# Router exponential at the second products, two top-k rounds at other places, first image ahead of the weight fold

## The diff under test

Three things move. The router's softmax is cut in two: the exponential becomes a step `exp`, run by ScalarE after the second first product of an expert (or directly ahead of `turnp`), and the rest becomes a step `prob` on VectorE, at the next attention step. In groups with four images to follow, the two top-k rounds that stood after step 10 of the first image go to the place ahead of step 2 (between the keys and the queries) and to the second image, behind step 8; three gaps change by 1 or 2. The first image is loaded and embedded ahead of the weight fold, W1 and W2 are loaded once the image has landed, and `scale_weights` runs behind the first normalisation.

```diff
-GAP = {1: 1, 2: 6, 3: 3, 4: 4, 5: 3, 6: 5, 7: 4, 8: 3, 9: 6, 10: 3, 11: 1, 12: 3}
+GAP = {1: 1, 2: 5, 3: 3, 4: 4, 5: 3, 6: 5, 7: 4, 8: 3, 9: 5, 10: 3, 11: 3, 12: 3}
...
-CALM = ({"mask": 3, 8: 1, 10: 2, 2: 1, "post": 1}, {"mask": ROUNDS})
+CALM = ({"mask": 3, 8: 1, 1: 1, 2: 1, "post": 1}, {"mask": 3, 8: ROUNDS})
...
-            put(GAP[1], ("attn", i + 1, 1))
+            put(GAP[1], ("attn", i + 1, 1), i, 1)
...
+def with_exponentials(steps):
+    merged, owed, ready = [], None, False
+    for step in steps:
+        if owed is not None and step == ("turnp", owed):
+            merged += ([("prob", owed)] if ready else [("exp", owed), ("prob", owed)])
+            owed, ready = None, False
+        merged.append(step)
+        if step[0] == "soft":
+            owed, ready = step[1], False
+        elif owed is not None and not ready and step[0] == "mm1" and step[2] == 1:
+            merged.append(("exp", owed))
+            ready = True
+        elif owed is not None and ready and step[0] == "attn":
+            merged.append(("prob", owed))
+            owed, ready = None, False
+    return merged
...
-    return steps
+    return with_exponentials(steps)
...
+                load_image(0)
                 sp.dma_start(cst[:, C_KD:C_ALL], const[:, C_KD:C_ALL]).then_inc(d_cst, 16)
-                load_image(0)
...
                     if p == 0:
+                        embed(i)
                         if i == 0:
                             fold_weights()
-                        embed(i)
...
+                    act.wait_ge(d_x, n_x)
                     for m in range(DH):
                         act.dma_start(aw32[:, RG + m, :, :], W1.rearrange("(h p) d -> p h d", h=DH)[:, :, P * m:P * (m + 1)])\
...
-                    elif step[0] == "soft":
+                    elif step[0] == "exp":
...
-                def scale_weights():
+                def take_folded():
...
+                def scale_weights():
...
+                def probabilities(g):
+                    n = SIZES[g]
                     dve.wait_ge(c_exp, g + 1)
...
-                scale_weights()
...
                         attention(*step[1:])
+                        if step == ("attn", 0, 0):
+                            take_folded()
                     elif step[0] == "norm1":
                         first_norm(step[1])
+                        if step[1] == 0:
+                            scale_weights()
...
+                    elif step[0] == "prob":
+                        probabilities(step[1])
```

## The program it belongs to

```python
# 32 images of 3x224x224, 32 texts of 128x256
h = patches(x) @ W_embed + b_embed + pos_embed          # 196 rows of 256
h = concatenate([h, txt], axis=1)                       # 324 rows of 256
# linear attention of 8 heads of 32 with per-head decay, group norm, gate and W2
h = h + attn(layernorm(h), Wq, Wk, Wv, W1, W2, gn_w, gn_b)
# expert choice: each of 8 experts takes its 81 best of the 324 rows of an image
z = layernorm(h)
probs = softmax(z @ gate_w.T)
g, m = top_k(probs.transpose(0, 2, 1), 81)
hid = gelu(z[m] @ w1[e])                                # 256 -> 1024
out = h + scatter_add(m, g * (hid @ w2[e]))
```

## Baseline

| what | value |
|---|---|
| median of 3 runs | 1994.72 us (1991.45 to 1996.81) |
| the profiled execution's own time | 1997.23 us |
| span in its profile | 1995.4 us |
| PE (TensorE matmul) | 1729.9 us, 87% |
| PEld (weight load) | 1336.9 us, 67% |
| DVE (VectorE) | 1322.5 us, 66% |
| ACT (ScalarE) | 810.5 us, 41% |
| POOL (GpSimd) | 768.0 us, 38% |
| granted TensorE clock, mean | 0.948 of full speed |

### Its profile

How to read it: one execution, slowest core, us unless ns; L and a number is a source line. 1 busy time by engine, 2 the same in 40 slices (tenths; PEclk the granted TensorE clock), 3 DMA queues, 4 the chain that set the end, 5 groups by cost and what they waited for, 6 DMA issues and landing times. The chain is left out here.

```text
span 1995.4 us, 38396 instructions
## 1 busy us (share of the span) xinstructions
PE 1729.9 (87%) x15238; PEld 1336.9 (67%) x15238; DVE 1322.5 (66%) x3275; ACT 810.5 (41%) x1502; POOL 768.0 (38%) x598
## 2 busy tenths in 40 slices
PE   4887786678989999999989998999899999889887
PEld 2565675567766777777767776677677777566576
DVE  3776776886678667776677667866686566644432
ACT  1121423434434445444444443434434444345454
POOL 0102332125433554235432643355424552455354
PEclk9998877879999999999999999999999999899999
DMA  9774686658767887688766876788767875455575
GB/s 131 168 188 62 109 193 142 135 140 183 161 147 145 162 176 165 131 161 173 166 124 130 174 163 147 134 170 175 160 132 148 165 164 145 99 159 150 151 226 153
DMA packets 215468, 304.64 MB, mean 153 GB/s; under 512 B 60642, under 2 KB 189882, under 8 KB 196858
## 3 DMA queue, kind: packets, MB, share of 16 engines
q1 hardware_dynamic: 139186, 123.86, 37.9%
q10 hardware_dynamic: 20552, 135.65, 20.1%
q0 software_dynamic: 55552, 42.68, 13.1%
HBM read 242.52 MB, written 59.41 MB: 151 GB/s over the span
## 5 line engine op out<-in xcount | busy, mean ns | idle before, releaser
L818 PE MATMUL pf<-xin,wr 128*128 128x324 f16 (+1 forms) x3456 | 494.5, 291 | 78.7 <-ACT h1f L959 62.5
L1442 POOL DMA_INDIRECT out_dram<-y,slout x200 | 354.9, 1775 | 466.3 <-ACT y L987 358.8
L840 PE MATMUL pf<-h,wr 128*128 128x324 f16 (+1 forms) x3456 | 468.2, 292 | 0.0
L818 PEld LDWEIGHTS pf<-xin,wr 128*128 128x128 f16 x3456 | 317.3, 99 | 207.2 <-ACT h1f L959 70.6
L959 ACT ACTIVATE h1f<-pf,wsc 128x324 f32<-128x324 f32 (+1 forms) x576 | 279.2, 497 | 330.3 <-PE pf L818 311.8
L1295 DVE SCALAR_TENSOR_TENSOR h<-h1f,wsc,h 128x648 f16<-128x648 f32 (+1 forms) x288 | 248.5, 872 | 229.7 <-ACT h L967 226.0
L840 PEld LDWEIGHTS pf<-h,wr 128*128 128x128 f16 x3456 | 320.6, 100 | 114.5 <-issue 3.3
L1427 POOL DMA_INDIRECT xg<-x_split,idx x256 | 278.0, 1086 | 285.2 <-DVE idx L1267 144.1
L611 PE MATMUL pa<-we,xt 128*98 128x256 f32 x768 | 176.7, 387 | 0.2 <-ACT xt L918 0.2
L976 ACT COPY yT<-pf 128x324 f32<-128x324 f32 (+1 forms) x144 | 55.2, 400 | 287.2 <-PE pf L840 286.6
L967 ACT ACTIVATE h<-h1f,wsc 128x648 f16<-128x648 f32 (+1 forms) x216 | 167.5, 775 | 7.0
(11 more groups left out here) (148 smaller groups left out, 2296.1 us busy)
## 6 DMA issues: line engine op xcount, KB each, us to landing
wr<-w_split ACTq DMA_DIRECT2D x128, 1024.0 KB, 6.3
xt<-in_x_dram SPq DMA_DIRECT2D x160, 196.0 KB, 6.4
xt<-in_x_dram SPq DMA_DIRECT2D x96, 189.0 KB, 11.1
w_split<-wr SPq DMA_DIRECT2D x16, 1024.0 KB, 5.1
raw<-in_L_ffn_w_dram SPq DMA_DIRECT2D x22, 512.0 KB, 7.7
xe<-in_x_dram SPq DMA_DIRECT2D x32, 196.0 KB, 8.9
out_dram<-h SPq DMA_DIRECT2D x32, 196.0 KB
x_split<-xhl SPq DMA_DIRECT2D x32, 196.0 KB
```

Source lines behind the costliest of these rows:

```text
L818: last = pe.matmul(pf[:, m % 2, 0:n], wr[:, e % 2, 0, wp, o:o + P], xin[:, e % 2, hf, xp, 0:n], start=k == 0, stop=k == 5)
L840: last = pe.matmul(pf[:, 2 + dh, 0:n], wr[:, e % 2, 1, wp, o:o + P], hidden(e)[:, hp, f, :], start=k == 0, stop=k == 3 * FO - 1)
L1442: pool.indirect_dma_start(out=out_rows, out_offset=bass.IndirectOffsetOnAxis(ap=slout[0:n, g % 2, e % NE, c:c + 1], axis=0), in_=y[0:n, e ...
```

## On the chip

The changed kernel takes 1978.42 us (median of 20 runs, 1972.99 to 1986.83) beside 1993.44 us for the kernel before on the same chips. Runs of one kernel spread by 14 to 21 us, in good part with the granted clock: of the changed kernel's 20 runs the fastest had 0.963 and the slowest 0.951.

A forecast was written before the change was run, and what follows sets the result against it. TensorE, busy 87% of the span and fed by ScalarE's gelu results, was taken as the pace. Exponential 14, rounds 6 less 2, and start 2 made 20 us less, to about 1975 us, range 1960 to 1990.

The forecast's parts named there:

- the moved exponential: At seven of nine softmaxes TensorE's gelu wait loses about 3 us, 21 us; some reappears elsewhere, so 14 us counted.
- both halves: Around 569 us ScalarE loads a table (1.28 us), idles 2.71 us for VectorE's shifted logits, then needs another table.
- The two top-k rounds: TensorE's wait for the keys (19.3 us) shortens, 6 us won in six groups; a round ahead of the index costs 2.
- The start: Embedding ahead of the fold, where TensorE waits 22.8 us for the fold's weights: 2 us won.
- a trade: The fold's scaling chain stands behind the embedding on VectorE, so most overlap is traded rather than won: 2 us.
- the image lands no earlier: At the start the first image arrives hardly earlier than before (24.86 us).
- The slow way that was named: Later top-k delays the index, up to 7.4 us in six groups: 44 against 22 us, about 2017 us; slower 0.04.

## Looking back

### Why the prediction was right on the whole, and in which terms it was wrong

The forecast was 20 us less, to 1975 us; measured was 12.4 us less by the ratio (9.6 to 15.3 us), with a median of 1978.42 us. The main cause is the moved exponential: moved alone it made the kernel 22.7 us faster, more than the whole change did. That the total came near the forecast is partly luck, since this term was too small, while two others that were counted as gains gave nothing or a loss.

- **The main cause, the exponential, was right in its mechanism and too small.** The prediction counted 14 us: seven waits of about 3 us, 21 us, less a third that was to come back elsewhere. With the exponential and the probabilities moved alone the kernel ran 22.7 us faster (interval 14.5 to 30.6 us). In the trace of before the seven waits are 3.13, 4.30, 1.61, 4.29, 4.29, 4.29 and 2.25 us, 24.2 us together; with the step moved TensorE's wait for gelu results fell by 25.1 us. Something did come back as foreseen: two waits for the probabilities, 6.9 us together. What the sum had left out is the clock. Behind the four long ones TensorE also ran at its lower level: six products took 1.80 us instead of 1.0 us, and the granted clock was 0.83 between 570 and 590 us before, 1.00 in the same window after the whole change. With the exponential moved alone all waits of TensorE together fell by 21.0 us, and its busy time for the same number of matmuls by 12.2 us. The second figure compares two single executions, of which the one of before was among the slower, so how much of the 22.7 us the clock gave was not measured apart.
- **Why there was a stall.** With the exponential replaced at its old place by a function without a table the seven waits sank from 24.2 to 9.7 us and the kernel ran 17.3 us faster (11.1 to 23.3 us). What was left stood where VectorE's shifted logits took 2.95 us or 2.96 us instead of 0.26 us; one of the four places where they were long in before was short in this trace, and that alone makes an estimated 2.7 us of the 14.5 us that the waits lost. So the loads and the late operand make about half of the stall each. The prediction had named both halves, the loads and ScalarE's idle time for VectorE. The Trainium skill, "ScalarE: Activation LUTs", section "Table sets: the hidden batching unit", advises to group calls by table set; here each of two loads took 1.283 us, and not fewer loads but another place for the same 16 loads gave the gain: behind the change the loads at the exponential are as many as before.
- **The two top-k rounds, counted as 6 us won and 2 us lost, were a wrong step.** The wait for the keys did shrink as argued, from 19.3 to 10.9 us, but a shorter wait was no shorter time. Other waits of TensorE were traded: that for `xs`, the second normalisation's result, fell from 37.4 to 4.7 us, while those for other tiles of the attention and the router rose, for `s` from 8.4 to 20.5 us, for `x2T` from 0.5 to 8.9 us, and for `sc` at two places from 17.1 to 27.0 us. With rounds and gaps put back in the changed kernel the ratio to before was 0.9935, with them 0.9938: worth nothing. Put beside the moved exponential, with the old start, they took its gain from 22.7 to 16.5 us, and moved alone, with the exponential still stalling, they made the kernel 16.5 us slower (11.3 to 21.5 us). That the parts do not add up is shown; by what mechanism the rounds cost so much beside the stalls was not settled.
- **The start, counted as 2 us won, had the wrong sign.** The prediction called the fold's scaling behind the normalisation a trade, and saw that the image lands no earlier. It missed that ScalarE's new wait for the image holds everything behind it in the same queue: the W1 and W2 requests, a table load of 1.28 us and the copies that the embedding needs. The embedding began at 29.73 us instead of 26.38 us and the first query multiplication at 51.57 us instead of 45.71 us. With that wait left out they began at 26.83 and 48.65 us; the kernel was then 13.9 us faster than before instead of 12.4 us, a difference within the intervals, so what the wait costs in time is not shown. In three pairs of kernels that differ in the start alone, the new start brought that multiplication later by 5.5 to 8.0 us at image 0 and by 2.8 to 6.9 us at image 10. In time, too, it lost in all three: alone it measured 5.0 us slower (0.6 us faster to 10.5 us slower), beside the exponential it took the gain from 22.7 to 12.9 us, and beside exponential, rounds and gaps from 16.5 (10.7 to 22.3 us) to 12.4 us. None of the three is clear of noise by itself; all point one way.
- **The slow way that was named did not come.** The index was to wait 7.4 us in all six groups; the wait for the packed indices is 18.6 us in 8 pieces after, 17.2 us in 3 before, the longest now 5.1 us.

Put on one after another, the parts lead from the exponential's 22.7 us to 12.4 us by two ways: over 12.9 us with the start first, over 16.5 us with rounds and gaps first. So the start gave back 4 to 10 us and the rounds and gaps up to 6 us; the intervals of these runs (each about 5 us either way, 8 us for the exponential alone) do not part the two further.

### What to carry to other kernels

Look for the place of a table change, not only for the number of loads: where two functions of different tables have to alternate, put the odd one where its engine's consumer works on something that needs neither, and have its operand ready before it comes up. A wait placed in an in-order queue delays all that stands behind it, a hoisted table load and the next stage's copies too, so ask what follows it there before using it to order transfers. Parts of a change that are each argued from one list of waits can trade the same time between them; run each alone and each left out.

### What the runs showed of the hardware that was not expected

One VectorE instruction of the same shape, the shifted logits with two operands in SBUF, took 0.26 us or near 3 us. In the kernel before it stood like this beside GpSimd's subtraction:

```profile
570.00 2.96 DVE L1214 TENSOR_TENSOR ldif<-lg,lmax 128x96 f32<-128x96 f32 x1
...
570.50 2.33 POOL L1402 TENSOR_TENSOR xhl<-xs,xhl 128x768 f16<-128x768 f32 x1
```

It ended at 572.96 us, 0.13 us after GpSimd's. The Trainium skill, "SBUF — State Buffer", section "SBUF: two separate sides", states that a VectorE operation with two SBUF inputs and a GpSimd operation that reads SBUF hold a shared pair of ports exclusively, whichever starts first. That the small operation waits for the large one agrees with this trace; that VectorE's record begins 0.50 us ahead of GpSimd's is not explained by it. All four long logits of before stand like this, 0.50 us ahead of a subtraction. At the three short ones of the same shape the subtraction was over, or began 2.87 us later. With the exponential's table function replaced, the second softmax's logits began 1.07 us ahead (564.66 us) and took 0.26 us:

```profile
565.73 2.34 POOL L1402 TENSOR_TENSOR xhl<-xs,xhl 128x768 f16<-128x768 f32 x1
```

No run took the subtraction away, so the cause is argued from this pattern.

ScalarE's table load ran ahead of the wait of the instruction it belongs to (569.00 us, while the operand came at 572.96 us). Such a load runs as soon as the queue reaches it: here it was hidden in the wait for an operand, and at the start it was held up behind the new wait for the image (26.94 us, against 13.34 us with that wait left out).
